# Last layer's results added to x in slot order, into an output buffer of four planes, with three result buffers

**Trace summary.** How to read it: one execution, slowest core, us unless ns; L and a number is a source line. 1 busy time by engine, 2 the same in 40 slices (tenths; PEclk the granted TensorE clock), 3 DMA queues, 4 the chain that set the end, 5 groups by cost and what they waited for, 6 DMA issues and landing times.

```text
span 419.5 us, 9418 instructions
## 1 busy us (share of the span) xinstructions
PE 378.7 (90%) x2289; PEld 319.5 (76%) x2289; DVE 300.0 (72%) x603; ACT 243.9 (58%) x591; POOL 242.2 (58%) x917
## 2 busy tenths in 40 slices
PE   6788886998998899999999999999989997999955
PEld 3566554774977778888888999999847775999955
DVE  3687778672777777777777677677686774888853
ACT  5655654751443444566555555555675656999952
POOL 1563464434267647677676776867448522488960
PEclk9889999999999999999999999999989998999996
DMA  7907897557575599799896576674061053698805
GB/s 267 368 8 265 252 360 244 224 226 309 198 279 195 199 302 288 284 307 214 314 204 252 205 285 212 238 286 166 2 243 46 2 227 156 271 368 356 360 0 200
DMA packets 17763, 96.27 MB, mean 229 GB/s; under 512 B 5186, under 2 KB 5738, under 8 KB 12906
## 3 DMA queue, kind: packets, MB, share of 16 engines
q1 hardware_dynamic: 17738, 95.98, 63.4%
HBM read 62.36 MB, written 15.47 MB: 186 GB/s over the span
## 4 chain that ended last, share of the span: by engine, by line
DVE 35%; ACT 18%; PE 17%; issue 16%; POOL 6%; POOLq 3%; DMA 1%; DVEq 1%; SPq 1%; ACTq 0%
DVE ps L901 14%; PE ps L1196 11%; ACT hidden_hi L585 11%; POOL residual L526 5%; DVE ps L886 4%; ACT hidden_hi L566 3%; DVE hidden_lo L905 3%; DVE hidden_lo L890 3%; ACT gelu_out L580 2%; DVE w_hi_lo L977 2%; PE ps L1372 2%; PE ps L1466 1%; ACT w_bot L649 1%; POOLq L518 1%; DMA b<-in_b_layer 1%
## 5 line engine op out<-in xcount | busy, mean ns | idle before, releaser
L1196 PE MATMUL ps<-tile_x,expert_weights 128*128 128x384 f32 x672 | 148.5, 345 | 10.2 <-DVE hidden_lo L905 8.0
L1196 PEld LDWEIGHTS ps<-tile_x,expert_weights 128*128 128x128 f32 x672 | 114.0, 188 | 28.2 <-DVE hidden_lo L905 23.5
L468 POOL TENSOR_TENSOR residual<-residual,tile_out 128x32 f32 x336 | 76.3, 269 | 61.7 <-DVE tile_out L911 61.7
L585 ACT CAST hidden_hi<-ps 128x384 fp32r<-128x384 f32 x112 | 53.9, 481 | 94.3 <-DVE ps L901 92.7
L905 DVE TENSOR_TENSOR hidden_lo<-ps,hidden_hi 128x384 fp32r<-128x384 f32 x112 | 62.4, 557 | 48.5 <-ACT hidden_hi L585 46.1
L1196 PE MATMUL ps<-hidden_hi,expert_weights 128*128 128x384 f32 x224 | 75.6, 338 | 1.0 <-DVE hidden_lo L905 1.0
L458 POOL CAST tile_x<-x_hi_lo 128x64 fp32r x336 | 63.4, 244 | 18.1 <-issue 17.8
L901 DVE TENSOR_TENSOR ps<-gelu_out,ps 128x384 f32<-128x384 f32 x112 | 62.3, 556 | 8.3 <-PE ps L1196 6.5
L1196 PE MATMUL ps<-x_hi_lo,shared_weights 128*128 (+1 forms) x192 | 56.3, 421 | 13.0 <-DVE hidden_lo L890 10.6
L580 ACT ACTIVATE gelu_out<-ps 128x384 f32<-128x384 f32 x112 | 55.7, 497 | 6.6 <-PE ps L1196 6.6
L1196 PEld LDWEIGHTS ps<-x_hi_lo,shared_weights 128*128 128x128 f32 x192 | 36.4, 196 | 27.5 <-DVE hidden_lo L890 16.3
(11 more groups left out here) (163 smaller groups left out, 531.8 us busy)
## 6 DMA issues: line engine op xcount, KB each, us to landing
expert_weights<-expert_weights_split SPq DMA_DIRECT2D x28, 1536.0 KB, 6.6
tile_weights<-w_hi_lo SPq DMA_DIRECT2D x23, 770.5 KB, 4.3
expert_weights_split<-expert_weights SPq DMA_DIRECT2D x8, 1536.0 KB, 8.7
weight_stage<-in_w_layer SPq DMA_DIRECT2D x8, 768.0 KB, 5.5
w_hi_lo<-in_w_layer SPq DMA_DIRECT2D x8, 384.0 KB, 7.6
x_raw<-in_x_feature SPq DMA_DIRECT2D x4, 512.0 KB, 6.0
x_slots<-in_x_feature SPq DMA_DIRECT2D x1, 2048.0 KB, 7.7
out<-out_rows SPq DMA_DIRECT2D x8, 256.0 KB, 2.0
```

Of the source, the lines that this page charges most:

```text
L468: last = pool.tensor_tensor(row, row, zs[:, par, q, :], ALU.add)
L585: act.copy(hh[:, c, 0:NT], bank(2 * c + 1, NT)).then_inc(f_hi, 1)
L1196: last = pe.matmul(out, w[a], m[b], start=start and n == 0, stop=stop and n == 2)
```

**Starting point.**

| what | us |
|---|---|
| median of 3 runs (421.76 to 422.15) | 422.12 |
| the profiled execution: its own time / its span | 421.34 / 419.5 |
| TensorE busy (90% of the span) | 378.7 |
| VectorE busy (72%) | 300.0 |
| ScalarE busy (58%) | 243.9 |
| GpSimd busy (58%) | 242.2 |
| GpSimd's adds of the last layer (168 of them, mean 272 ns) | 39.5 |

**Task.**

```python
x = x + L0(x, cond_8)     # mixture of 8 experts, top 2 for each batch, and a shared expert
x = x + L1(x, cond_8)     # linear layer with 8 low-rank adapters weighted by cond_8
x = x + L2(x, cond_8)     # one weight matrix for each batch, mixed from 8 by cond_8
x = x + L3(x, cond_8)     # each batch goes to one expert
return x                  # (128 batches, 32 tokens, 128 features), float32

def L3(x, onehot):
    e = argmax(onehot, -1)
    up = einsum('bsd,bhd->bsh', x, W_up[e]) + b_up[e]
    gate = einsum('bsd,bhd->bsh', x, W_gate[e]) + b_gate[e]
    return einsum('bsh,bdh->bsd', silu(up) * gate, W_down[e]) + b_down[e]
```

**Change tried.** Tile results are no longer added to `res` in place. The sum of a result and the slot's x, read from `x3s`, goes to a new buffer `yout`, which takes the place of `res` in memory and holds each batch's 32 tokens in four planes: plane w has tokens w, w+4, w+8 and so on. Both operands of the add are read with a stride of four elements, and the operands of the final transposes become contiguous. There are three result buffers, not two. Empty batches are dealt to padding slots by slot number modulo 12, so that two tiles in a row share one only beyond the fourth slot of the later tile; an adder waits for its own earlier adds only ahead of slot 4. GpSimd adds tiles 0 to 19, VectorE tiles 20 to 22.

```diff
+OUT3 = 3
+PADS = 12
+FREE3 = PADS - TB3
...
-        BP = B + TB
+        BP = B + PADS
...
-        zs3 = at("tile_out3", RH + 18432, [P, 2, TB3, S])
+        zs3 = at("tile_out3", RH + 18432, [P, OUT3, TB3, S])
+
+        yout = at("out_feature", RC, [P, 4, BP, S // 4])
...
+        def fourths(row):
+            return row.rearrange("p (r w) -> p w r", w=4)
+
+        def out_row(b):
+            return yout[:, :, bass.ds(b, 1), :].rearrange("p w a r -> p w (a r)")
...
-            pool.sem_inc(e_add, CREDIT)
+            pool.sem_inc(e_add, OUT3)
...
-            def add3(t, par):
+            def add3(t, buf):
...
                 pool.wait_ge(e_out, finished(t))
-
-                pool.wait_ge(e_add, t + CREDIT)
                 for q in range(TB3):
-                    row = res[:, bass.ds(rows[q], 1), :].rearrange("p a s -> p (a s)")
-                    last = pool.tensor_tensor(row, row, zs3[:, par, q, :], ALU.add)
+                    if q == FREE3:
+                        pool.wait_ge(e_add, t + OUT3)
+                    last = pool.tensor_tensor(out_row(rows[q]), fourths(zs3[:, buf, q, :]),
+                                              fourths(x3s[:, bass.ds(TB3 * t + q, 1), :].rearrange("p a s -> p (a s)")), ALU.add)
                 last.then_inc(e_add, 1)
-            with pool.Fori(0, (T3 - 2) // 2) as i:
-                for par in range(2):
-                    add3(2 * i + par, par)
-            if T3 % 2:
-                add3(T3 - 3, 0)
+            with pool.Fori(0, (T3 - 3) // OUT3) as i:
+                for buf in range(OUT3):
+                    add3(OUT3 * i + buf, buf)
+            for t in range((T3 - 3) // OUT3 * OUT3, T3 - 3):
+                add3(t, t % OUT3)
...
-            def result3(t, par, k):
+            def result3(t, j, par, k):
                 act.wait_ge(e_down, finished(t))
                 act.wait_ge(e_add, reusable(t))
-                act.activation(zs3[:, par, :, :].rearrange("p q s -> p (q s)"), bank(4 + par, NT3), ACT.Identity,
+                act.activation(zs3[:, j % OUT3, :, :].rearrange("p q s -> p (q s)"), bank(4 + par, NT3), ACT.Identity,
                                bias=bias3(k, 4)).then_inc(e_out, 1)
...
             def empty_slots3():
                 dve.wait_ge(late_tables, 1)
-                late_step(dve.scalar_tensor_tensor(out=empty3.rearrange("p (t q) -> p t q", q=TB3),
-                                                   in0=found3.rearrange("p (t q) -> p t q", q=TB3), scalar=0.0,
-                                                   in1=kc[0:1, None, C_PAD:C_PAD + TB3].to_broadcast([1, T3, TB3]),
+                whole = SL3 // PADS * PADS
+                late_step(dve.scalar_tensor_tensor(out=empty3[:, 0:whole].rearrange("p (t q) -> p t q", q=PADS),
+                                                   in0=found3[:, 0:whole].rearrange("p (t q) -> p t q", q=PADS), scalar=0.0,
+                                                   in1=kc[0:1, None, C_PAD:C_PAD + PADS].to_broadcast([1, whole // PADS, PADS]),
                                                    op0=ALU.is_equal, op1=ALU.mult))
+                late_step(dve.scalar_tensor_tensor(out=empty3[:, whole:], in0=found3[:, whole:], scalar=0.0,
+                                                   in1=kc[0:1, C_PAD:C_PAD + SL3 - whole], op0=ALU.is_equal, op1=ALU.mult))
...
-            for t in range(T3 - 2, T3):
-                _, rows = nc.values_load_multi_w_load_instructions(
-                    batch3[0:1, TB3 * t:TB3 * (t + 1)], engines=DVE, min_val=0, max_val=BP - 1,
-                    skip_runtime_bounds_check_because="the table holds batches and empty ones")
+            _, rows = nc.values_load_multi_w_load_instructions(
+                batch3[0:1, TB3 * (T3 - 3):], engines=DVE, min_val=0, max_val=BP - 1,
+                skip_runtime_bounds_check_because="the table holds batches and empty ones")
+
+            dve.wait_ge(e_add, T3 - 3 + OUT3)
+            for t in range(T3 - 3, T3):
                 dve.wait_ge(e_out, finished(t))
-
-                if t == T3 - 2:
-                    dve.wait_ge(e_add, T3 - 2 + CREDIT)
-                else:
-                    dve.wait_ge(last_add, 1)
                 for q in range(TB3):
-                    row = res[:, bass.ds(rows[q], 1), :].rearrange("p a s -> p (a s)")
-                    last = dve.tensor_tensor(row, row, zs3[:, t % 2, q, :], ALU.add)
+                    if q == FREE3 and t > T3 - 3:
+                        dve.wait_ge(last_add, t - T3 + 3)
+                    last = dve.tensor_tensor(out_row(rows[TB3 * (t - T3 + 3) + q]), fourths(zs3[:, t % OUT3, q, :]),
+                                             fourths(x3s[:, TB3 * t + q, :]), ALU.add)
                 last.then_inc(last_add, 1)
...
-            pe.wait_ge(last_add, 2)
+            pe.wait_ge(last_add, 3)
             for n in range(NG):
-                tokens = res[:, n * G:(n + 1) * G, :].rearrange("p b s -> p (b s)").rearrange("p (r w) -> p w r", w=4)
                 for w in range(4):
-                    last = pe.transpose(bank(n)[:, w * P:(w + 1) * P], tokens[:, w, :], ident)
+                    last = pe.transpose(bank(n)[:, w * P:(w + 1) * P], yout[:, w, n * G:(n + 1) * G, :].rearrange("p b r -> p (b r)"), ident)
                 last.then_inc(y_turn, 1)
```

More of the change, by code:

```diff
@@ L79 @@
 C_PAD = C_T + 40
-C_FULL = C_PAD + TB
+C_FULL = C_PAD + PADS
 C_Y = C_FULL + CEIL
@@ L115, in constants @@
     c[:, C_T:C_T + 40] = np.arange(40)
-    c[:, C_PAD:C_PAD + TB] = B + 1 + np.arange(TB)
+    c[:, C_PAD:C_PAD + PADS] = B + 1 + np.arange(PADS)
     c[:, C_FULL:C_FULL + CEIL] = TB * np.arange(CEIL) + 1
@@ L705, in tile3 @@
                 if result:
-                    result3(t - 2, j % 2, (j - 2) % BUFS3)
+                    result3(t - 2, j - 2, j % 2, (j - 2) % BUFS3)
                 hi3(t, j % 2)
@@ L721, in _ @@
             for t in range(T3 - 2, T3):
-                result3(t, t % 2, t % BUFS3)
+                result3(t, t, t % 2, t % BUFS3)
             for n in range(0, NG, 2):
```

**Outcome.** Change in run time: +3.1%.

The changed kernel takes 434.89 us (433.60 to 435.64, 4 runs), beside 421.94 us for the kernel before on the same chip: ratio 1.0306, 95% interval 1.0285 to 1.0327. It is 3.1% slower, about 13 us; the prediction was 421.0 us, with a range of 419.3 to 422.5.

The account below looks back on a forecast made before the run. The prediction took TensorE to set the pace through the middle of the last layer. From 422.1 us it took 1.2 for the shorter tail and added 0.1 for routing preparation: 421.0 us, range 419.3 to 422.5.

Parts of the forecast that it names:

- Nobody waits for GpSimd in the middle, so nothing happens there: Middle of the last layer: TensorE sets the pace, so freeing GpSimd from waiting 0.24 us per tile gains nothing.
- GpSimd is done near 403.1: Tail: with three buffers and no wait per tile, GpSimd ends near 403.1; before, its last add ran to 406.47.
- If each add grew by 0.08 us, 425 us or more: Strongest way to slower: strided adds cost GpSimd about 2.5 us a tile against TensorE's 2.13; chance of slower 0.17.
- The warning: GpSimd's add reads two strided operands, one at a further computed address; 0.08 us more each brings about 425 us or more.
- The tail gets 1.2 us shorter: Tail: VectorE adds three tiles without gaps, ending between 408.0 and 408.7; transposes start 0.9 to 1.6 us earlier; 1.2 us counted.
- VectorE's load of 24 batch numbers: Tail: VectorE, free at 404.62, loads these first and was estimated to start adding between 404.7 and 405.3.
- The clock is 0.50 again, and the planes give nothing: Final transposes: they begin at granted clock 0.50 again; contiguous operands count nothing, as the clock, not the stride, sets their pace.
- the 3 us that were foreseen: Ahead of the final transposes: TensorE still idles about 3 us, so the clock is expected at 0.50 again.

**Why the prediction was wrong.**

**The main cause.** Each add now reads x at a slot address that GpSimd's sequencer has to work out in the loop. Issuing eight adds takes it 1.6 us a tile (8 x 0.2) where it took just under 1 (8 x 0.12), so it comes late to the load of the next tile's batch numbers, and that load, 0.57 us without copies of tile weights beside it and up to 1.7 us with them, no longer hides behind the adds. A tile costs GpSimd about 3.1 us in the middle and 2.87 on the mean of its 20 tiles (362.72 to 420.19 us), TensorE needs 2.13 (15.00 us for 127 products, 18 to a tile), and three result buffers don't cover 20 such tiles. With the loop written out, which makes the slot addresses constants, the kernel took 422.19 us, 1.0043 times the kernel before, and the changed one 1.0306 times. With the loop kept and the add back in place, so that it has no second run-time address, it took 420.50 us, 0.9995 times; with the second address and contiguous operands 431.54 us, 1.0261 times. Issue and load act together: without the weight copies, address steps kept, it took 423.73 us. What each takes away alone (11.3 and 9.5 of the 11.9 us by which the stage from GpSimd's first add to the first transpose grew) can't be added.

**"Nobody waits for GpSimd in the middle, so nothing happens there": the step that failed.** It was nearly true of the kernel before, where TensorE was busy for all of 15 us. But in this very stretch ScalarE once waited for GpSimd:

```profile
381.54 0.48 ACT L696 ACTIVATE tile_out<-ps,tile_weights 128x256 f32<-128x256 f32 x1 [0.19 <-POOL residual L526]
```

The margin was only that of a 2.13 us tile over 1.8 us of issue and load (8 x 0.12 and a median load of 0.81). I looked at GpSimd's busy time, which doesn't hold its address steps and loads. The change took the wait for the last add of the tile before (0.24 us) away, and put some 0.6 us of issue and the part of the load that no longer hides in its place. So "GpSimd is done near 403.1", which the shorter tail was built on, missed too: it ended at 420.2. The Trainium skill describes this in Perfetto Trace Analysis, section Sequencer Loop: an engine instruction is pushed into a queue, and with a control instruction the sequencer will "start executing in ucode". If the load of batch numbers is taken for such a control instruction, the trace agrees: adds already queued ran on beside a load that lasted from 385.4 to 387.0 us, and no further one started before it had ended.

**"If each add grew by 0.08 us, 425 us or more": the right side, by another way.** The warning named the further computed address, but priced it as execution of the add. Its own terms give more than it says: 20 tiles at 2.5 us against 2.13 are 7.4 us, so up to 428 us, less what the buffers absorb. The strided add grew by 55 ns, from 253 to 308. Made contiguous it ran in 252 ns, and the kernel still took 1.0261 times the kernel before. The stride is a side cost: 2.4 us of the stage there, by one trace of each; where the issue was cured, it left GpSimd at 2.3 us a tile and the kernel at 1.0043. The Trainium skill, GPSIMD Engine Reference, section Performance pitfalls for Q7 kernels, says that such a kernel's reads of SBUF with a step over 8 bytes cost about 2.9 cycles an element and not 1.9, half as much again. The step here is 16 bytes and the add a built-in one; these runs agree in direction, and the whole add grew by 22%.

**"The tail gets 1.2 us shorter": right mechanism, too large, and hidden.** With the in-place add kept beside three buffers, the last read-out waited for TensorE alone, VectorE began at 404.63 and added three tiles in 3.23 us, and the stage was 0.83 us shorter (48.21, not 49.04). Of that 0.53 us lay in the tail, where TensorE stood idle for 3.43 us and not 3.96. The term that was too small is VectorE's load of 24 batch numbers: the prediction let it add 0.1 to 0.7 us after it was free, and it stood for 1.17 us, beside a load of 1.62 us. The kernel's time ratio was 0.9995 (0.9976 to 1.0013): a gain of that size isn't shown in it. In the changed kernel itself VectorE waited 2.77 us for GpSimd, and nothing of this was left.

**"The clock is 0.50 again, and the planes give nothing": right.** The changed kernel's transposes began at a granted clock of 0.50 (1.2 GHz of 2.4), after TensorE had stood idle for 5.05 us; with the add in place beside three buffers it was 0.50 after 3.43 us as well, near the 3 us that were foreseen. Between the first and the second copied bank lie 0.86 us (424.80 to 425.66) with planes, and 0.86 us (420.19 to 421.05) with the strided rows in the kernel whose adds were made contiguous: the same pace at the same clock.

**What to carry to other kernels.**

An engine that fills its own queue has two times: what it executes, and what its sequencer needs to work out addresses and load registers. Look at both before you give an inner loop one more run-time address; "not waited for" is worth only the distance between the larger of the two and the pace of the bound. Where an operand's address depends on the loop counter alone, writing the loop out makes it a constant, and here that was worth about 11 us. A load into registers at the top of each tile was free here only while enough queued adds lay ahead of it.

**What the runs showed of the hardware.**

A load of 8 values into GpSimd's registers took 0.57 us when no copies ran, and up to 1.73 us beside copies between SBUF buffers. In the changed kernel the loads from 410 to 416 us, beside no copies, were all short:

```profile
L531 POOLq TENSOR_LOAD <-slot_batch x3: 566/567/569, 410.4 to 415.2; - x3
```

With the refills left out all 20 were between 562 and 575 ns. That a load of a few words depends on traffic by a factor of three I had not expected. On GpSimd a second run-time address raised the step ahead of an add from 46 to 74 ns and put an ALU step of 32 ns before most; an add was issued each 0.2 us, where it had been each 0.12 us. These two steps are 60 ns of the 80; the rest lies between the steps. An add of two sources of 32 elements took GpSimd 252 ns contiguous and 308 ns when both sources had a step of 16 bytes and the result lay in four planes, and the eight of a tile took 1.72 and 2.14 us at the shortest. VectorE started one each 0.135 us, strided or not; a single one took it 211 ns strided and 192 in place.
